# First attention of a two-layer kernel: scores issued in pairs of heads over four row groups, three banks for each kind, dummy matmuls placed elsewhere

## The edit

Scores of two heads of both kinds are issued together, 8 matmuls over the four row groups, with three banks for each kind. Probabilities times v get one bank (`ps_o`) in half rounds, and transposes and projections share one bank (`ps_x`). The transpose of the maxima is one instead of four. ACT copies q and k out of PSUM and POOL splits them into high and low parts (before: ACT and DVE); `stack` has five slots instead of four. The dummy matmuls leave the steps that have both kinds; 3 of them precede each pair where only first scores are computed, 1 where only second ones are, and 56 stand beside the top-k search. The gate arithmetic on DVE moves from ahead of the first batch into its steps, and `spread` is built during the top-k search. The loop over the middle batches is unrolled.

```diff
+SET_STEPS = 17
+SLOTS = 5
+TOPK_WARM = 56
+        ps_s, ps_t, ps_o, ps_x = banks[0:3], banks[3:6], banks[6], banks[7]
...
+            [("oT0", -1, s_ok, 4, 0), ("mT3", -1, s_mcp, 4, 3), ("v", 0, s_vs, 1, 0), ("oT1", -1, s_ok, 4, 1),
+             ("mT0", 0, s_mcp, 4, 0), ("xT", 1, s_ht, 1, 0), ("q", 1, s_qc, 1, 0), ("oT2", -1, s_ok, 4, 2),
+             ("mT1", 0, s_mcp, 4, 1), ("k", 1, s_kc, 1, 0), ("h2T", -2, s_h2, 1, 0), ("oT3", -1, s_ok, 4, 3),
+             ("mT2", 0, s_mcp, 4, 2)]]
...
-            with eng.Fori(1 + past, B - 1) as b:
-                body(b)
-            for b in range(B - 1, B + past):
+            for b in range(1 + past, B + past):
...
@@ POOL @@
+            def split(b, part):
...
+                gp.tensor_copy(flat(hi), raw[:, part, :]).then_inc(high, 1)
+                gp.wait_ge(high, b + 1)
+                gp.tensor_tensor(flat(lo), raw[:, part, :], flat(hi).bitcast(F32), ALU.subtract).then_inc(low, 1)
...
@@ ACT @@
             def copy_pv(b, g):
...
-                nc.scalar.activation(ot[:, g % 2, :], ps_pv[g % 2][:, :], ACT.Copy).then_inc(s_ot, 1)
+                nc.scalar.activation(ot[:, g % 2, :], ps_o[:, :], ACT.Copy).then_inc(s_ot, 1)
...
@@ ACT @@
+            def body(b):
+                for p in range(16):
+                    bb, off, m = b_step(b, p)
+                    if has(b, off):
+                        exp_fill(bb, m)
+                        exp_fill(bb, m + 1)
+                    if p in (0, 4, 8, 12) and has(b, -1):
+                        copy_turned(b - 1, p // 4)
...
@@ DVE, ahead of the first batch @@
-            def gates():
@@ DVE, in steps 0, 2, 4, 6 of the first batch @@
+            def gates(part):
...
-            def keep_warm(bank):
-                mm(bank[:, :], spread[:, 0:128], spread[:, 0:512], start=True, stop=True)
+            def keep_warm(bank, n):
+                mm(bank[:, 0:n], dummy[:, 0:128], dummy[:, 0:n], start=True, stop=True)
...
@@ PE @@
+            def fill(b, p):
+                bb, off, m = b_step(b, p)
+                two_a, two_b = has(b, 0), has(b, off)
+                h, n, ka = 2 * p, 32 * b + 2 * p, 4 * b + p // 4
+                mm_, kb = 32 * bb + m, 4 * bb + m // 8
+                if two_a:
+                    if p % 4 == 0:
+                        pe.wait_ge(s_st[ka % SLOTS], loaded(ka))
                     ge(pe, s_a_max, n - 1)
+                if two_b:
+                    if m % 8 == 0:
+                        pe.wait_ge(s_mrow[kb % SLOTS], 16 * (kb // SLOTS + 1))
+                    ge(pe, s_exp, mm_ - 1)
+                if two_a and not two_b:
+                    for _ in range(3):
+                        keep_warm(ps_s[n % 3], 512)
+                elif two_b and not two_a:
+                    keep_warm(ps_t[mm_ % 3], 512)
                 for t in range(NT):
+                    half_a = slice(t * T, (t + 1) * T)
+                    tok = slice(t * 128, (t + 1) * 128)
+                    for i in range(2):
+                        if two_a:
+                            rows = slice(32 * ((h + i) % 4), 32 * ((h + i) % 4) + 32)
+                            w = h // 4 % 2
+                            ins = mm(ps_s[(n + i) % 3][:, half_a], stack[rows, ka % SLOTS, 0, w, tok],
+                                     stack[rows, ka % SLOTS, 1, w, :], start=True, stop=True)
+                            if t == NT - 1:
+                                ins.then_inc(s_a_full, 1)
+                        if two_b:
+                            rows = slice(32 * ((m + i) % 4), 32 * ((m + i) % 4) + 32)
+                            w = m // 4 % 2
+                            ins = mm(ps_t[(mm_ + i) % 3][:, half_a], stack[rows, kb % SLOTS, 1, w, tok],
+                                     stack[rows, kb % SLOTS, 0, w, :], start=True, stop=True)
+                            if t == NT - 1:
+                                ins.then_inc(s_b_full, 1)
...
-                for x_ in range(2 * NT):
-                    ins = nc.tensor.transpose(ps_m[0][0:8, x_ * 128:(x_ + 1) * 128],
-                                              mhl[:, g, x_, :, :].rearrange("p j s -> p (j s)").bitcast(F32), ident)
-                ins.then_inc(s_mtr, 1)
+                nc.tensor.transpose(ps_x[0:32, 0:128], mhl[:, g, :, :, :].rearrange("p j s x -> p (j s x)").bitcast(F32),
+                                    ident).then_inc(s_mtr, 1)
...
             def before_first():
                 warm_up(ps_b[1], 5)
-                pe.wait_ge(s_set, 20)
-                pe.wait_ge(s_gs, 1)
+                pe.wait_ge(s_rowc, 3)
+                pe.wait_ge(s_dum, 1)
...
             ins.then_inc(s_rt, 1)
+            for _ in range(TOPK_WARM):
+                keep_warm(ps_m[0], 512)
             pe.wait_ge(s_ge, 16)
```

More of the change, by code:

```diff
@@ L356, in ge, with b_step, pv_step, loaded @@
                 eng.wait_ge(s, value)
[L359 to L365, removed]
+        def b_step(b, p):
+            m = 2 * p - B_LAG
+            return (b - 1, -1, m + 32) if m < 0 else (b, 0, m)
+        def pv_step(b, p):
+            r, t = (p - 11) // 2, (p - 11) % 2
+            return (b - 1, -1, r + 8, t) if r < 0 else (b, 0, r, t)
+        def loaded(k):
+            return 64 * (k // SLOTS + 1) + 16
         held = [0]
@@ L390, in _ @@
             sp.dma_start(rb2_s[:, :], rb2).then_inc(s_small, 16)
-            sp.wait_ge(s_const, 4)
-            for g in range(G):
+            sp.wait_ge(s_const, 5)
+            for g in range(SLOTS):
                 sp.dma_start(stack[3::16, g, 1, :, :].bitcast(F32),
@@ L397, in load_stack @@
             def load_stack(b, g):
+                k = 4 * b + g
                 if g == 0:
@@ L401, in load_stack @@
                     sp.wait_ge(s_qlo, b + 1)
[L402 removed]
+                ge(sp, s_b_full, 8 * (k - SLOTS) + 8)
                 rows_g = slice(32 * g, 32 * g + 32)
[L404 to L407, removed]
+                h, dst = hl[rows_g, b % 2], stack[:, k % SLOTS]
+                for part, src in ((0, h[:, 2:0:-1]), (1, h[:, 2:4]), (2, h[:, 0:2])):
+                    sp.dma_start(dst[part::4].bitcast(F32), src.bitcast(F32)).then_inc(s_st[k % SLOTS], 16)
+                sp.dma_start(dst[3::16, 0].bitcast(F32),
+                             zeros[:, :].rearrange("p (w t) -> p w t", w=2)).then_inc(s_st[k % SLOTS], 16)
             def load_max(b, g):
[L410 to L412 removed]
+                k = 4 * b + g
+                sp.wait_ge(s_mcp, k + 1)
+                sp.dma_start(stack[3::16, k % SLOTS, 0, :, :].rearrange("p w (x t) -> p (w x) t", x=NT).bitcast(F32),
+                             mrow[:, g, :].bitcast(F32)).then_inc(s_mrow[k % SLOTS], 16)
             def body(b):
+                if has(b, 0):
+                    load_stack(b, 2)
                 if has(b, -1):
@@ L487, in spread_v @@
                 gp.tensor_copy(v32[:, :, hh, 0:HS], vs[:, :, hh, :]).then_inc(s_vc, 1)
+            def split(b, part):
+                hi, lo = ((2, 0), (1, 3))[part]
+                copied, high, low = ((s_qc, s_qhi, s_qlo), (s_kc, s_khi, s_klo))[part]
+                gp.wait_ge(copied, b + 1)
+                if b >= 2:
+                    for g in range(G):
+                        k = 4 * (b - 2) + g
+                        gp.wait_ge(s_st[k % SLOTS], loaded(k))
+                flat = lambda i: hl[:, b % 2, i, :, :].rearrange("p w t -> p (w t)")
+                gp.tensor_copy(flat(hi), raw[:, part, :]).then_inc(high, 1)
+                gp.wait_ge(high, b + 1)
+                gp.tensor_tensor(flat(lo), raw[:, part, :], flat(hi).bitcast(F32), ALU.subtract).then_inc(low, 1)
             def body(b):
@@ L624, in _, with exp_fill @@
             nc.scalar.activation(silu_t[:, :], we("ct"), ACT.Exp, scale=-1.0).then_inc(s_seta, 1)
-            def exp_fill(b, r, j):
-                n = 32 * b + 4 * r + j
+            act.wait_ge(s_setp, 2)
+            nc.scalar.activation(gate8[:, :, :].rearrange("p a c -> p (a c)"), ps_a[0][0:8, :],
+                                 ACT.Copy).then_inc(s_rowc, 1)
+            def exp_fill(b, m):
+                n, r, j = 32 * b + m, m // 4, m % 4
                 act.wait_ge(s_b_full, n + 1)
@@ new lines, in copy_max, with copy_raw @@
+                k = 4 * b + g
+                act.wait_ge(s_mtr, k + 1)
+                if k >= 4:
+                    act.wait_ge(s_mrow[(k - 4) % SLOTS], 16 * ((k - 4) // SLOTS + 1))
+                nc.scalar.activation(mrow[:, g, :], ps_x[0:32, 0:128], ACT.Copy).then_inc(s_mcp, 1)
+            def copy_raw(b, part):
+                act.wait_ge([s_q, s_k][part], b + 1)
+                ge(act, [s_qlo, s_klo][part], b)
+                nc.scalar.activation(raw[:, part, :], ps_x[:, :], ACT.Copy).then_inc([s_qc, s_kc][part], 1)
@@ new lines, in body @@
+            def body(b):
+                for p in range(16):
[5 more added lines that the diff above has]
+                        copy_turned(b - 1, p // 4)
```

(108 more changed lines are left out.)

226 lines of the change are left out of this document (64 added, 162 removed).

## The program it belongs to

```python
h = _layernorm(x, axis=-1) * (1 + ca) + sa
q1, k1, q2, k2, v = (einsum('btc,hcd->bhtd', h, w) for w in (wq1, wk1, wq2, wk2, wv))
w1 = softmax(einsum('bhtd,bhsd->bhts', q1, k1) * inv_sqrt_d, axis=-1)
w2 = softmax(einsum('bhtd,bhsd->bhts', q2, k2) * inv_sqrt_d, axis=-1)
wei = w1 - lamb * w2
out = einsum('bhts,bhsd->bhtd', wei, v)
...
x = x + ga * (1.0 - lamb) * (_layernorm(out) * ln_gamma + ln_beta)
...
_, seq_ids = top_k(route_e, S // 2)     # the top-k search, in the first mixture of experts
```

## The kernel as it stood

| | |
|---|---|
| median of 3 runs | 836.27 us |
| profiled execution | 830.06 us, span 828.3 us |
| busy, share of the span | PE 85%, PEld 58%, DVE 65%, ACT 59%, POOL 34% |
| granted TensorE clock, mean | 0.908 of full |
| chain that ended last | PE 61%, DVE 13%, ACT 12%, issue 9% |

### One profiled run, no edit

The page is one execution under the profiler, slowest core; times in us unless marked ns, Lnnn a source line. Parts: engine busy times, 40 slices in busy tenths (PEclk is TensorE's granted clock), DMA queues, the critical chain, the costliest instruction groups (busy, mean ns, idle before and its releaser), DMA issues.

```text
span 828.3 us, 17060 instructions
## 1 busy us (share of the span) xinstructions
PE 702.0 (85%) x5377; PEld 477.7 (58%) x5408; DVE 537.7 (65%) x1278; ACT 488.8 (59%) x1052; POOL 281.4 (34%) x450
## 2 busy tenths in 40 slices
PE   6688988888898899891866899898889878999996
PEld 4354545555554554340765566565556567989895
DVE  3765777777777773048555978888888813653445
ACT  1245766766766674451014888899889966253431
POOL 1300032230413213120465677777777810000000
PEclk9666999999999995586886989999999998999999
DMA  7432112211211210000001210121012000000000
GB/s 283 137 101 59 42 45 56 52 42 41 62 40 43 60 44 2 0 1 0 1 10 42 51 40 21 46 51 38 23 41 51 2 1 1 8 8 13 6 7 14
DMA packets 17050, 32.81 MB, mean 40 GB/s; under 512 B 4498, under 2 KB 9787, under 8 KB 16484
## 3 DMA queue, kind: packets, MB, share of 16 engines
q1 hardware_dynamic: 16820, 28.95, 13.0%
q0 software_dynamic: 176, 3.17, 1.0%
HBM read 8.95 MB, written 1.07 MB: 12 GB/s over the span
## 4 chain that ended last, share of the span: by engine, by line
PE 61%; DVE 13%; ACT 12%; issue 9%; POOL 3%; DMA 1%; DVEq 1%; ACTq 1%; SPq 0%; POOLq 0%
PE bank L1269 11%; PE bank L1289 9%; PE bank L1585 8%; PE bank L1532 5%; PE bank L1460 4%; ACT prob L742 3%; PE bank L1471 3%; DVE negmax L905 2%; PE bank L1450 2%; PE bank L1297 2%; ACT hid L799 2%; PE bank L1373 2%; PE bank L1316 2%; DVE negmax L1097 2%; PE bank L1305 2%
## 5 line engine op out<-in xcount | busy, mean ns | idle before, releaser
L905 DVE TENSOR_REDUCE negmax<-bank 128x2 f32<-128x512 f32 x256 | 170.8, 688 | 78.6 <-PE bank L1269 75.4
L631 ACT ACTIVATE probs<-bank 128x512 f32<-128x512 f32 x256 | 149.4, 601 | 105.8 <-PE bank L1273 105.4
L579 POOL TENSOR_TENSOR dec<-clip,w_late 128x512 f32<-128x512 f32 x128 | 138.9, 1091 | 50.3 <-DVE clip L1090 45.2
L1269 PE MATMUL bank<-stack 32*128 32x256 f32 x512 | 123.5, 351 | 25.1 <-DVE negmax L905 15.1
L1273 PE MATMUL bank<-stack 32*128 32x256 f32 x512 | 124.6, 352 | 3.4 <-ACT probs L631 3.4
L742 ACT ACTIVATE prob<-dec,negmax 128x256 f32<-128x256 f32 x256 | 116.6, 510 | 17.3 <-DVE negmax L1097 15.9
L1269 PEld LDWEIGHTS bank<-stack 32*128 32x128 f32 x512 | 75.7, 201 | 87.3 <-DVE negmax L905 44.1
L1090 DVE TENSOR_SCALAR clip<-bank 128x512 f32<-128x512 f32 x128 | 87.1, 681 | 31.1 <-PE bank L1450 29.4
L1460 PE MATMUL bank<-w_early,prob 128*128 128x128 f32 x512 | 86.9, 294 | 15.3 <-ACT prob L742 14.9
L799 ACT ACTIVATE hid<-bank,w_late 128x256 f32<-128x256 f32 x144 | 57.3, 473 | 70.1 <-PE bank L1532 70.0
L1097 DVE TENSOR_REDUCE negmax<-dec 128x2 f32<-128x512 f32 x128 | 86.2, 674 | 0.0
(11 more groups left out here) (227 smaller groups left out, 959.4 us busy)
## 6 DMA issues: line engine op xcount, KB each, us to landing
stack<-hl SPq DMA_DIRECT2D x96, 128.0 KB
stack<-hl SPq DMA_DIRECT2D x128, 64.0 KB, 2.1
w_late<-in_late SPq DMA_DIRECT2D x1, 3379.0 KB, 14.6
tabs<-table_rows POOLq DMA_DIRECT2D x1, 3072.0 KB, 11.4
w_early<-in_early SPq DMA_DIRECT2D x1, 1160.0 KB, 5.3
x_all<-in_x SPq DMA_DIRECT2D x1, 1024.0 KB, 7.3
out<-x_all SPq DMA_DIRECT2D x8, 128.0 KB, 1.9
stack<-zeros SPq DMA_DIRECT2D x32, 16.0 KB
```

Source lines behind the costliest of these rows:

```text
L579: gp.tensor_tensor(dec[:, u % 4, :], clip[:, u % 2, :], wl("decay"), ALU.mult).then_inc(c_mul, 1)
L631: nc.scalar.activation(probs[:, r % 2, j, :], ps_b[j % 2][:, :], ACT.Exp, scale=SCALE0).then_inc(s_exp, 1)
L905: nc.vector.tensor_reduce(negmax[:, u // 2, u % 2, :, j], ps_a[j % 2][:, :].rearrange("p (t k) -> p t k", t=NT), AX.X, ALU.max, negate=Tru ...
L1269: ins_a = mm(ps_a[j % 2][:, t * T:(t + 1) * T], stack[rows_a, g, 0, w, t * 128:(t + 1) * 128], stack[rows_a, g, 1, w, :], start=True, stop ...
```

## On the chip

Change in run time: -8.5%.

The kernel takes 761.23 us (756.17 to 763.1, 4 runs) against 833.51 us before (825.56 to 841.68, 4 runs): a ratio of 0.915, 95% interval 0.906 to 0.924. The profiled execution spans 759.7 us, 68.6 less than before.

A forecast was written before the change was run, and what follows sets the result against it. The prediction took PE (TensorE) to bound a batch, 29.4 us against about 25 for DVE (VectorE). Gains of 35 (batches), 6 and 7 (start, end) and 3 (top-k search) sum to 51 us: 836 - 51 = 785 us, range 750 to 822.

The forecast's parts named there:

- Four row groups at once: Score matmuls: 8 for two heads of each kind take 0.8 to 1.0 us, instead of 1.0 us plus two waits.
- TensorE wait for VectorE behind each round of probabilities times v: Steady stretch before the change: PE waits 0.2 to 0.4 us for DVE ahead of the next fill, also behind each round.
- One shared bank for transposes and projections: Middle batches: this bank, emptied by ACT behind two exponentials, costs perhaps 1.5 us more.
- The clock of the middle batches: Without dummies the clock falls: batch near 50 us, kernel about 930, or near 860 if half fall; chance of slower 0.09.
- Opening: Slow start of the kernel: more dummies and gate arithmetic moved off it should give 6 us.
- Closing: Slow end of the kernel, clock 0.50 at 315 to 335 us: more dummies there should give 7 us.
- Top-k search: Dummies during the search lift the clock of 0.63 behind it and give 3 us.
- main term: Middle of the kernel: 31 us for each of 7 batches, a gain of 35 us.

## Looking back

### Why the time fell, and where the prediction was right and wrong

**Main cause.** The row maxima on VectorE no longer wait for TensorE. A middle batch had 35.5 us with 27.0 us of VectorE work and 8.5 us of waiting; it now has 27.1 us with 25.5 us of work and 1.6 us of waiting, at full TensorE clock in both. The profiled span fell by 68.6 us. The stretch from the first exponential to the last maximum fell by 66.7 us, of which 56 are VectorE's waiting (77.0 to 21.0 us) and 11 its work. What ended the waiting is less sharply shown than that it ended. The part with the largest effect in the runs is the third bank of scores: with two banks for each kind the changed kernel took 824.5 us, where the old kernel took 826.5 us on the same chip (one run each).

**It is not the bank alone.** With single heads in place of pairs, two banks instead of three cost only 21 us (774.2 against 753.0 us; 29.1 against 26.8 us a batch). Pairs over two banks are the worse partner: both banks must be free at once, so VectorE stands still for 0.59 us in pair after pair. That is 4.6 us a batch at full clock, and the TensorE clock fell to 0.72 to 0.80 in three batches on top. From the old 35.5 us to the 29.1 us of single heads over two banks, 6.4 us a batch, 1.5 us is work taken off VectorE (the low parts of q and k went to GpSimd). Putting dummy matmuls back cost 1.1 us in the changed kernel, so leaving them out has a part of about that size. For what is left, some 4 us, the trace shows the place and no run isolates it: in the old kernel VectorE waited about 0.75 us seven times a batch behind a whole round of probabilities times v, 16 matmuls of 1.0 us in all between two fills, while one reduction lasts 0.69 us. The changed kernel issues rounds in halves of 8. With single heads over two banks VectorE did not wait behind a half round that stood alone (0.57 us), only where other work came with it. That cutting the rounds won these 4 us is argued from this, not shown; the single transpose of the maxima and the new places of the projections changed with it.

**Four row groups at once: right direction, term mis-sized.** The prediction put a pair of steps at 0.8 to 1.0 us of TensorE, read from a spacing of 0.1 us in the kernel before, and so had TensorE set the batch, with 29.4 us against VectorE's 25 us. The trace after shows four matmuls starting within 0.01 us, the other four 0.22 us later, and 0.44 us for a pair: eight matmuls in the time that four took. That is why a batch came out at 27.1 us and not at the forecast 31 us, and why TensorE (23.9 us busy) stopped being the bound: VectorE is, with 25.5 us of work. In the trace before, 0.1 us is the distance between weight loads, which overlap the matmuls; the matmuls stand in twos, 0.2 us apart, and where two heads met there, their eight took as little as in the changed kernel (four starts at 132.66 to 132.68 us, four at 132.89 to 132.90). The prediction also had TensorE wait for VectorE behind each round of probabilities times v. The 0.41 us that it read behind one round is idle time of the weight loads; the next scores started as soon as the round let them, and it was VectorE that waited, 0.77 us behind that round. The Trainium skill, page "TensorE: Matmul & The Clock Gate", section "Packing small matmuls — row/col tiling", says that matmuls on distinct row groups run concurrently, with starts about 4 ns apart; the trace agrees, with four starts within 0.01 us. The overlap is needed: with the second head made to wait for the end of the first, a pair took 1.11 us at full clock, a batch 39.8 to 55.3 us at clocks from 0.81 down to 0.50, and the kernel 910.6 us. Issuing in pairs is not what buys it: heads issued singly over three banks took 753.0 us.

**One shared bank for transposes and projections: not settled.** The prediction set 1.5 us a batch aside for it. VectorE's whole waiting in a batch is 1.6 us (from 111 us on no single wait of 0.5 us or more), so the bank costs the batch no more than that; how much of it is the shared bank's, no run separates.

**The clock of the middle batches: right.** The prediction's way to the slow side, that without dummies the clock falls, did not come: it is 1.00 in every middle batch from 84 us on. But it was a real danger. With pairs over two banks and no dummies the clock fell to 0.72 to 0.80 after a batch at 1.00. With dummies it was 0.90 to 1.00, but a batch at full clock took 1.6 us longer, which cancelled the gain (824.5 us both times).

**Opening: wrong.** The prediction gave 6 us of gain to the opening dummies and the gate arithmetic moved away. The first exponential came 5.5 us later instead (53.5 against 48.0 us, behind 18 maxima in both kernels). Three dummies stand ahead of each pair and make up 8.6 of the 24.5 us of the chain from 29.0 to 53.5 us, at a mean clock of 0.65. Without any dummies it came at 47.9 us, where the old kernel had it. The loss was made up before the first batch was over: its last maximum, the 32nd, ended at 64.9 against 65.4 us, and at 61.0 us without dummies. So the opening brought 0.5 us by that mark, with 4 more to be had.

**Closing: right in size, wrong in cause.** It won 8.5 us, 23.0 to 14.5 us, with the clock at 1.00 instead of 0.55. The prediction gave 7 us and named the dummies. Without them the closing still ran at full clock and took 12.25 us. What holds the clock there, no run settles.

**Top-k search: wrong.** The 56 dummies lifted the clock from 0.60 to 0.99 and won none of the 3 us forecast, as the search is a chain on VectorE: 17.7 us before and after, 18.0 us without dummies. The stretch behind it, from there to the first probabilities of the next attention, took 53.3, 53.6 and 54.0 us, with the clock at 0.82 each time: the 0.63 that the prediction read as the clock behind the search is the mean of a stretch whose first 8.7 us lie in the search.

**The sum.** Forecast was 35 + 6 + 7 + 3 = 51 us. The spans show 66.7 - 5.5 + 8.5 less 1 elsewhere, 68.6 us. Term by term, cut at the 32nd maximum: the seven batches brought 60.7 us where 35 were forecast (256.0 against 195.3 us up to the last maximum), the opening 0.5 for 6, the closing 8.5 for 7, the search nothing for 3. So 761.2 us lies inside the stated 750 to 822 us although its main term was 26 us too small; that two other terms were 8.5 us too large together made up part of it, and that is luck. The forecast's error is the pair, 0.9 against 0.44 us, 16 times a batch, partly hidden by the new bound on VectorE. All dummies that the change placed cost 9 us: without them the kernel took 751.9 against 761.2 us (4 runs each, not side by side); 5.6 us of it is the earlier first exponential and 2.2 us the shorter closing.

### What to carry to other kernels

Where one engine fills banks for another and has other work to do in between, compare the longest piece of that work with what the consumer has in stock: with two banks, a piece longer than one consumer step (here 1.0 us against 0.69) left the consumer waiting about 0.75 us in seven of eight cases. A third bank and a piece cut in two are the things to try; here the third bank was worth 2.3 us a batch by a run of its own, and the cut was not run by itself. Small matmuls on distinct row groups overlap whenever their waits are already met; read their cost from starts in a trace, and do not take the spacing of weight loads for an issue cost. A dummy matmul is worth only what a run without it shows: a higher clock gains nothing where another engine's chain sets the time.

### What the runs showed of the hardware

The order of issue within a pair does not decide the overlap. With a head's four matmuls issued together, so that the third and fourth use the row groups of the first and second, still four matmuls started within 0.01 us (150.52 to 150.53), the other four 0.21 us later, and the first head's exponential waited until 151.09. The records do not name the row group, but they say which matmuls raise a semaphore's count, and in this kernel those are each head's second half, third and fourth in the program's order. In all 83 pairs of that run between 80 and 220 us, the four that start together raise no count and the four behind them do: the second head's first half started ahead of the first head's second half, though it was issued behind it. So matmuls on free row groups started ahead of earlier ones whose row group was taken. The Trainium skill, page "TensorE: Matmul & The Clock Gate", section "Packing small matmuls — row/col tiling", says that matmuls start and end strictly in program order. The starts in this trace do not, and the measurement decides; ends are modelled in these records and decide nothing. Two matmuls on one row group started 0.22 us apart whether one head was in flight (160.29 and 160.51 in the kernel before) or two (132.68 and 132.90).

Full clock in every middle batch went with TensorE busy 23.9 of 27.1 us (changed kernel, no dummies). With two banks for each kind, one batch with 23.6 of 31.7 us was at full clock too, and the three behind it were at 0.72 to 0.80. The kernel with the second head held back had TensorE busy 52.4 of 55.3 us and stayed at 0.50. In these rows the clock does not follow the busy share.
